# The per-head softmax chain on undivided exponentials, with more TensorE fillers and new instruction orders

**Profile.** The page is one execution under the profiler, slowest core; times in us unless marked ns, Lnnn a source line. Parts: engine busy times, 40 slices in busy tenths (PEclk is TensorE's granted clock), DMA queues, the critical chain, the costliest instruction groups (busy, mean ns, idle before and its releaser), DMA issues.

```text
span 173.4 us, 3283 instructions; the slowest of 8 cores (171.0 to 173.4 us)
## 1 busy us (share of the span) xinstructions
PE 145.6 (84%) x1014; PEld 99.8 (58%) x1014; DVE 143.9 (83%) x231; ACT 87.8 (51%) x117; POOL 50.2 (29%) x61
## 2 busy tenths in 40 slices
PE   6988978888989899989887797977795899898990
PEld 5866756565765677655654464536463466546540
DVE  0547978999999999999997998999996686694952
ACT  2024388599868756354690698657017006035230
POOL 0001020320026063452008076003932630806600
PEclk9995799999999999999999999999997899999999
DMA  4999990000001233221340016222116236204044
GB/s 136 261 306 323 331 330 30 2 0 0 4 0 31 60 100 89 83 75 56 85 191 4 2 33 219 83 86 103 49 41 247 73 95 214 87 10 189 0 189 189
...
## 3 DMA queue, kind: packets, MB, share of 16 engines
...
...
## 4 chain that ended last, share of the span: by engine, by line
PE 27%; ACT 20%; issue 19%; DVE 19%; DMA 7%; POOL 4%; DVEq 1%; SPq 0%; ACTq 0%; POOLq 0%
PE w_unit L390 9%; DVE g L761 7%; PE out_unit L473 4%; ACT g L551 4%; DMA early_sb<-in_first 4%; ACT cum L535 4%; POOL w L615 3%; PE out_unit L464 3%; ACT g L547 3%; PE head_ps L327 3%; ACT w L526 3%; ACT cum L531 3%; DVE cum L679 3%; DVE cum L664 2%; DVE w L769 2%
## 5 line engine op out<-in xcount | busy, mean ns | idle before, releaser
L615 POOL TENSOR_TENSOR w<-w,g 128x799 f32<-128x799 f32 (+1 forms) x15 | 28.0, 1880 | 35.6 <-ACT g L551 35.1
L761 DVE TENSOR_TENSOR_SCAN g<-scan_unit,g 128x800 f32<-128x800 f32 x16 | 29.6, 1847 | 4.0 <-PE scan_unit L430 3.8
L390 PE MATMUL w_unit<-x,wa_scaled 128*128 128x512 f32 (+1 forms) x64 | 26.8, 544 | 6.7 <-ACT w L526 3.1
L547 ACT ACTIVATE g<-g 128x1600 f32<-128x1600 f32 (+2 forms) x10 | 12.7, 1268 | 30.6 <-DVE g L761 30.6
L327 PE MATMUL head_ps<-idle 128*128 128x224 f32 x92 | 23.7, 402 | 1.8 <-DVE idle L630 1.6
L520 ACT ACTIVATE g<-w_unit,bias_w 128x800 f32<-128x800 f32 x16 | 14.8, 924 | 19.6 <-PE w_unit L390 13.3
L430 PE MATMUL scan_unit<-stack,sel 96*128 96x100 bf16 (+2 forms) x288 | 17.8, 204 | 6.8 <-DVE g L761 3.5
L430 PEld LDWEIGHTS scan_unit<-stack,sel 96*128 96x128 bf16 x288 | 14.7, 98 | 14.4 <-issue 12.1
L651 DVE BATCH_NORM_STATS2 bn<-x 128x6 f32<-128x400 f32 x32 | 16.1, 563 | 8.1 <-DMA x<-in_x 8.1
L464 PE MATMUL out_unit<-x,residual 128*128 128x512 f32 (+2 forms) x48 | 20.2, 546 | 2.2 <-DVE w L769 2.0
L390 PEld LDWEIGHTS w_unit<-x,wa_scaled 128*128 128x128 f32 x64 | 11.7, 200 | 17.3 <-issue 17.1
...
## 6 DMA issues: line engine op xcount, KB each, us to landing
...
```

The lines of the kernel that those rows point to most:

```text
L390: last = nc.tensor.matmul(w_unit[:, lo:hi], wa_scaled[n][:, :], xt[n][:, h * HALF + lo:h * HALF + hi], start=True, stop=True)
L547: act.activation(cut(gt[n], h), cut(gt[n], h), ACT.Ln, scale=LN_SCALE).then_inc(lng_done, halves(h))
L615: pool.tensor_tensor(cut(wt[n], h), cut(wt[n], h), cut(gt[n], h), ALU.mult).then_inc(y_done, 1)
L761: dve.tensor_tensor_scan(half(gt[n], h), scan_unit[:, 0:HALF], half(gt[n], h), gt[n][:, HALF - 1:HALF] if h else 1.0, ALU.mult, ALU.add).t ...
```

**Old kernel.**

| what | value |
|---|---|
| median of 3 runs | 175.39 us (174.72 to 175.63) |
| profiled execution | 174.94 us |
| its span on the slowest core (core 2) | 173.4 us (cores 171.0 to 173.4) |
| TensorE busy | 145.6 us, 84% |
| VectorE busy | 143.9 us, 83% |
| ScalarE busy | 87.8 us, 51% |
| GpSimd busy | 50.2 us, 29% |
| granted TensorE clock, median of each die | 0.975 and 0.980 |

**Reference program.**

```
# h = group-normalised x (32 groups); each of 8 heads has hd = 16 channels; T*V = 1600 places
w      = conv1x1(h, Wa) + ba                      # 128 channels x 1600
w_sq   = w * w
normed = w_sq / max(cumsum(w_sq), 1e-12) + denom_bias
tmp    = sum over hd of normed, times temp        # 8 heads x 1600
Pi     = softmax(tmp, over the 1600 places)
dots   = cumsum(w_sq * Pi) / (cumsum(Pi) + 1e-8)
y      = -(w * Pi) / (1 + dots)
out    = x + relu(conv1x1(y, Wp) + bp + h)
```

**Change tried.** The exponentials E are no longer divided by their sum. TensorE writes one row of 102 columns into PSUM: the sum of everything before the stretch (with the 1e-8 folded into the matrix `before`) less the last value ahead, that last value, and E itself. VectorE scans this row, multiplies it floored by its own scan, takes the reciprocal and makes the inverse row. The sum reaches the result as a scale inside the Ln of g, after a ScalarE copy (sigma) into SBUF. Five VectorE steps per image go (rsum, the three lines of p, and the first column of U). The constants get two more 128x128 matrices. TensorE has 102 fillers for 78, with new places for them, and all five orders are written anew. `FINE` is empty, so each image still has two scan steps. The ScalarE, GpSimd and SyncE lists and the declarations are left out here.

```diff
@@ -41,8 +41,9 @@
 FLOOR = 2.0 ** -64
 LN_SCALE = 2.0 ** -32
 FLT_MAX = 3.0e38
-MATRICES = ["ident", "same", "before", "shift"]
-EARLY_PARTS = [C, C, C, 3, 3 + SIXTEENTHS]
+G_START = 1 / FLOOR
+MATRICES = ["ident", "same", "before", "shift", "unshift", "share"]
+EARLY_PARTS = [C, C, C, 3, 2 + SIXTEENTHS]
 LATE_PARTS = [C] * len(MATRICES) + [PER_QUARTER * ROWS, C, PER_QUARTER * C]
 EARLY_COLS, LATE_COLS = sum(EARLY_PARTS), sum(LATE_PARTS)

...
     "PE": """
-        busyh.0.11 onehot.0 onehot.1 mean.0 var.0 busyh.0.2 wide.0.0 bias.0 mean.1 busyh.0.2 wide.0.1 var.1
-        busyh.0.6 wide.1.0 busyh.0.1 bias.1 busyh.0.1 mean.2 busyh.0.2 var.2 wide.1.1 bias.2 busyh.0.1 heads.0
-        wide.2.0 mean.3 busyh.1.1 var.3 wide.2.1 bias.3 rmax.0 busyh.1.6 wide.3.0 busyh.1.2 heads.1 busyz.2
-        mean.4 sums.0 wide.3.1 var.4 rmax.1 busyz.3 wide.4.0 heads.2 sums.1 wide.4.1 rmax.2 busyz.5 sums.2
-        wide.5.0 heads.3 inv.0.0 busyz.5 rho.0.0 busyz.2 rmax.3 busyh.4.3 inv.0.1 busyh.4.3 heads.4 rho.0.1
-        bias.4 rmax.4 sums.3 res.0.0 inv.1.0 proj.0.0 sums.4 rho.1.0 res.0.1 wide.5.1 inv.1.1 proj.0.1 rho.1.1
-        wide.6.0 busyh.5.3 inv.2.0 res.1.0 rho.2.0 busyh.5.2 heads.5 zero.1.0.1 inv.2.1 rmax.5 proj.1.0 rho.2.1
-        wide.6.1 res.1.1 inv.3.0 proj.1.1 sums.5 wide.7.0 rho.3.0 res.2.0 proj.2.0 inv.3.1 wide.7.1 heads.6
-        res.2.1 proj.2.1 rmax.6 rho.3.1 res.3.0 inv.4.0 zero.3.0.3 sums.6 zero.3.0.1 heads.7 rho.4.0 proj.3.0
-        rmax.7 inv.4.1 res.3.1 rho.4.1 proj.3.1 sums.7 inv.5.0 res.4.0 rho.5.0 res.4.1 inv.5.1 proj.4.0 proj.4.1
-        rho.5.1 res.5.0 res.5.1 inv.6.0 zero.5.1.2 rho.6.0 zero.5.1.4 inv.6.1 proj.5.0 rho.6.1 proj.5.1 res.6.0
-        inv.7.0 res.6.1 rho.7.0 zero.6.1.4 inv.7.1 proj.6.0 rho.7.1 proj.6.1 res.7.0 proj.7.0 res.7.1 proj.7.1
+        busyh.0.12 mean.0 var.0 busyh.0.3 wide.0.0 onehot.0 onehot.1 bias.0 busyh.0.1 mean.1 busyh.0.1 var.1
+        wide.0.1 bias.1 busyh.0.5 wide.1.0 mean.2 busyh.0.4 wide.1.1 var.2 busyh.0.3 heads.0 wide.2.0 bias.2
+        rmax.0 busyh.1.10 wide.2.1 mean.3 busyh.1.4 wide.3.0 var.3 heads.1 sums.0 busys.0.0.2 wide.3.1
+        busys.0.0.6 rmax.1 wide.4.0 busys.0.0.5 bias.3 sums.1 busys.0.0.1 heads.2 mean.4 busys.0.0.1 wide.4.1
+        var.4 busys.0.0.3 rmax.2 wide.5.0 sums.2 inv.0.0 bias.4 heads.3 rho.0.0 res.0.0 zero.0.0.2 inv.0.1
+        zero.0.0.4 heads.4 rho.0.1 rmax.3 zero.0.0.1 proj.0.0 inv.1.0 rmax.4 sums.3 res.0.1 rho.1.0 sums.4
+        wide.5.1 inv.1.1 proj.0.1 wide.6.0 rho.1.1 busyh.5.7 inv.2.0 busyh.5.1 res.1.0 rho.2.0 busyh.5.1 heads.5
+        zero.1.0.2 inv.2.1 rmax.5 proj.1.0 rho.2.1 busyh.6.2 wide.6.1 sums.5 inv.3.0 res.1.1 proj.1.1 rho.3.0
+        wide.7.0 busyh.6.4 inv.3.1 busyh.6.2 res.2.0 rho.3.1 proj.2.0 heads.6 wide.7.1 res.2.1 proj.2.1 inv.4.0
+        rmax.6 busyh.7.2 rho.4.0 busyh.7.1 res.3.0 proj.3.0 sums.6 inv.4.1 heads.7 res.3.1 rho.4.1 proj.3.1
+        rmax.7 inv.5.0 busyo.4.1.2 res.4.0 rho.5.0 res.4.1 sums.7 inv.5.1 proj.4.0 rho.5.1 proj.4.1 busyh.8.1
+        inv.6.0 busyh.8.2 res.5.0 rho.6.0 res.5.1 zero.5.0.1 inv.6.1 proj.5.0 rho.6.1 proj.5.1 res.6.0 inv.7.0
+        res.6.1 rho.7.0 zero.6.0.6 inv.7.1 proj.6.0 rho.7.1 proj.6.1 res.7.0 proj.7.0 res.7.1 proj.7.1
     """,
...
     "DVE": """
-        stats.0 stats.1 mr.0 const.0 stats.2 cum.0.0 stats.3 cum.0.1 mr.1 ratio.0.0 stats.4 cum.1.0 mr.2
-        ratio.0.1 stats.5 max.0 cum.1.1 cum.2.0 mr.3 maxs.0 stats.6 maxh.0 cum.2.1 ebias.0 ratio.1 stats.7
-        ratio.2 rsum.0 max.1 p.0 maxs.1 d.0 cum.3.0 u.0 maxh.1 ru.0 ebias.1 invrow.0 cum.3.1 max.2 rsum.1 maxs.2
-        p.1 cum.4.0 maxh.2 d.1 ebias.2 u.1 ratio.3 ru.1 rsum.2 invrow.1 p.2 cum.4.1 d.2 b.0.0 u.2 max.3 ru.2
-        maxs.3 invrow.2 scan.0.0 maxh.3 ratio.4 b.0.1 ebias.3 mr.4 max.4 maxs.4 scan.0.1 rsum.3 maxh.4 p.3
-        ebias.4 d.3 u.3 b.1.0 ru.3 final.0.0 invrow.3 scan.1.0 cum.5.0 rsum.4 b.1.1 cum.5.1 scan.1.1 final.0.1
-        b.2.0 p.4 ratio.5 scan.2.0 max.5 d.4 maxs.5 b.2.1 u.4 maxh.5 ru.4 ebias.5 final.1.0 scan.2.1 cum.6.0
-        invrow.4 cum.6.1 b.3.0 rsum.5 final.1.1 p.5 scan.3.0 d.5 ratio.6 final.2.0 cum.7.0 max.6 cum.7.1 maxs.6
-        b.3.1 final.2.1 maxh.6 scan.3.1 ebias.6 u.5 ratio.7.0 ru.5 ratio.7.1 rsum.6 invrow.5 p.6 b.4.0 d.6 max.7
-        u.6 maxs.7 scan.4.0 final.3.0 maxh.7 b.4.1 ebias.7 ru.6 invrow.6 scan.4.1 final.3.1 rsum.7 b.5.0 p.7 d.7
-        scan.5.0 u.7 ru.7 b.5.1 invrow.7 final.4.0 final.4.1 scan.5.1 b.6.0 scan.6.0 b.6.1 final.5.0 scan.6.1
-        final.5.1 b.7.0 scan.7.0 b.7.1 final.6.0 scan.7.1 final.6.1 y.7.1 final.7.0 final.7.1
+        stats.0 stats.1 mr.0 const.0 stats.2 mr.1 cum.0.0 stats.3 cum.0.1 cum.1.0 ratio.0.0 ratio.0.1 cum.1.1
+        max.0 mr.2 maxs.0 stats.4 maxh.0 stats.5 cum.2.0 ebias.0 ratio.1 cum.2.1 stats.6 cum.3.0 max.1 ratio.2
+        maxs.1 cum.3.1 d.0 maxh.1 u.0 ebias.1 ru.0 mr.3 invrow.0 stats.7 d.1 ratio.3 max.2 cum.4.0 u.1 maxs.2
+        ru.1 maxh.2 invrow.1 ebias.2 cum.4.1 mr.4 d.2 b.0.0 u.2 ru.2 scan.0.0 invrow.2 ratio.4 b.0.1 max.3
+        maxs.3 max.4 scan.0.1 maxs.4 maxh.3 ebias.3 final.0.0 b.1.0 maxh.4 d.3 ebias.4 u.3 ru.3 invrow.3
+        scan.1.0 d.4 cum.5.0 b.1.1 cum.5.1 scan.1.1 final.0.1 b.2.0 ratio.5 scan.2.0 max.5 u.4 maxs.5 ru.4 b.2.1
+        invrow.4 maxh.5 ebias.5 final.1.0 scan.2.1 cum.6.0 d.5 b.3.0 u.5 cum.6.1 ru.5 scan.3.0 invrow.5
+        final.1.1 b.3.1 ratio.6 scan.3.1 final.2.0 max.6 cum.7.0 maxs.6 cum.7.1 b.4.0 final.2.1 maxh.6 scan.4.0
+        ebias.6 ratio.7.0 ratio.7.1 final.3.0 b.4.1 d.6 max.7 u.6 maxs.7 ru.6 scan.4.1 invrow.6 final.3.1 b.5.0
+        maxh.7 ebias.7 scan.5.0 d.7 b.5.1 u.7 ru.7 scan.5.1 invrow.7 final.4.0 b.6.0 final.4.1 scan.6.0 b.6.1
+        final.5.0 scan.6.1 final.5.1 b.7.0 scan.7.0 b.7.1 final.6.0 scan.7.1 final.6.1 y.7.1 final.7.0 final.7.1
     """,
...
@@ -122,6 +125,16 @@
 def finals(n, h, on_act):

     return 2 * sum((i in FINAL_ON_ACT) == on_act for i in range(n)) + h + 1
+
+
+def scan_steps(n):
+
+    return 4 if n in FINE else 2
+
+
+def before_step(n, q):
+
+    return sum(scan_steps(i) for i in range(n)) + q


 def half_before(n, h):
@@ -257,11 +270,8 @@
         y_dve, one_hot_done = sem("y_dve"), sem("one_hot_done")
         qmax_done, qspread_done, qmax_ps, rmax_done, ebias_done = (
             sem("qmax_done"), sem("qspread_done"), sem("qmax_ps"), sem("rmax_done"), sem("ebias_done"))
-        e_done, sums_ps, rsum_done, d_start_done, p_done, p_before_done, d_done = (
-            sem("e_done"), sem("sums_ps"), sem("rsum_done"), sem("d_start_done"), sem("p_done"), sem("p_before_done"),
-            sem("d_done"))
-        u_done, ru_done, u_first_done, rho_done, inv_done = (
-            sem("u_done"), sem("ru_done"), sem("u_first_done"), sem("rho_done"), sem("inv_done"))
+        e_done, sums_ps, sigma_done, d_done = sem("e_done"), sem("sums_ps"), sem("sigma_done"), sem("d_done")
+        u_done, ru_done, rho_done, inv_done = sem("u_done"), sem("ru_done"), sem("rho_done"), sem("inv_done")
         rest_done, lo_done = sem("rest_done"), sem("lo_done")
         parts_out = [sem(f"parts_out{n}") for n in range(N)]
         stacked = [sem(f"stacked{n}") for n in range(N)]
@@ -346,6 +356,25 @@

                 for _ in range(times):
                     one(out_unit[:, 0:BUSY], idle[:, 0:C], idle[:, :])
+
+            def busy_in_scan(n, q, times):
+
+                if n or q:
+                    pe.wait_ge(g_done, before_step(n, q))
+                for _ in range(times):
+                    one(scan_unit[:, 0:BUSY], idle[:, 0:C], idle[:, :])
+
+            def busy_in_wide(n, h, times):
+                if n or h:
+                    pe.wait_ge(wsq_done, 2 * n + h)
+                    pe.wait_ge(w_done, 2 * n + h)
+                for _ in range(times):
+                    one(w_unit[:, 0:BUSY], idle[:, 0:C], idle[:, :])
+
+            def busy_before_residual(n, h, times):
+                free_for_z(n, h)
+                for _ in range(times):
+                    one(z_unit(n, h)[:, 0:BUSY], idle[:, 0:C], idle[:, :])

             def add_zero(n, h, times):

@@ -398,7 +427,7 @@
                 elif n >= 2:

                     pe.wait_ge(inv_done, n - 1)
-                    pe.wait_ge(u_first_done, n - 1)
+                    pe.wait_ge(sigma_done, n - 1)
                 pe.wait_ge(ratio_done, upto(n, 1))
                 for q in range(PER_QUARTER):
                     for j in range(4):
@@ -415,51 +444,64 @@
             def sums(n):

                 pe.wait_ge(e_done, n + 1)
-                one(soft_at(n, SIXTEENTHS, SIXTEENTHS + 1), mat["same"], esum[:, n:n + 1])
-                one(soft_at(n, SIXTEENTHS + 1, SIXTEENTHS + 2), mat["before"], esum[:, n:n + 1])
-                one(soft_at(n, SIXTEENTHS + 2, SIXTEENTHS + 3), mat["shift"], E[:, n % 2, SIX - 1:SIX]).then_inc(sums_ps, 1)
-
-            def spread(n, which, h, done):
-
-                for j in (2 * h, 2 * h + 1):
-                    for q in range(PER_QUARTER):
```

(192 more changed lines are left out.)

14 lines of the change are left out of this document (10 added, 4 removed).

**Outcome.** The kernel now needs 1.2% less time.

The changed kernel takes 173.28 us (median) beside 175.51 us: a ratio of 0.9882, with an interval of 0.9843 to 0.9921, so about 2.1 us less where 5 us were forecast. The profiled execution took 173.52 us, its slowest core (core 1) 172.0 us; the others lie between 168.4 and 171.1 us.

A forecast was written before the change was run, and what follows sets the result against it. The prediction took VectorE to bound the kernel where the change acts; 4.5 us of freed steps plus 1.5 us of stack wait less 1 us of costs gave 5 us, so 170.4 us, range 166.5 to 174.0 us.

The forecast's parts named there:

- The sum of VectorE's steps: Small VectorE chain: about 0.8 us per image, 6.4 us over eight, 5.6 us net, some 4.5 us before the tail.
- VectorE bounds the kernel there, so its time comes through: Before the loose tail, VectorE busy 19.48 of 20 us from 40 to 60 us: some 4.5 us should come through.
- The wait for image 5's stack: In the tail TensorE waited 1.98 us; an earlier inverse row for image 5 was to bring 1.5 us back.
- The rival: TensorE fillers ahead of wide products, heads and sums delay VectorE's chain, freed time becomes waiting: about 177.5 us; slower 0.10.
- the 1 us that the forecast set against its gain: 24 more TensorE fillers, an identity matmul and ScalarE copy per image, 128 KB more constants ahead of input: 1 us lost.

**Why the prediction was right in its direction and wrong in its size.**

- **The main cause of the small gain.** The kernel got 2.1 us faster (ratio 0.9882) instead of the forecast 5 us because the last stretch took the lead back (5.2 us at the second half of image 5's scan, 2.9 us at the next scan, on cores with a full clock): the scans now reach image 6 before its stack (the rows that TensorE spreads over the channels) has landed. In the changed kernel an 800 KB store stands ahead of the last two of the three parts of image 6 on the one DMA queue; the last part takes 6.08 us to land, TensorE idles 1.89 to 2.47 us on all eight cores, and on six of them its clock then falls to the lower level (1.2 GHz) for a while. With nothing changed but two stores put behind the stacks of images 6 and 7, no core waited there, all eight kept the upper level from 130 to 150 us, and the kernel took 168.2 us (ratio 0.9632), 4.4 us less. The same move in the kernel before the change brought nothing (1.0031): there the stack had landed 1.4 us before TensorE came to it (core 1), so the change laid this cost bare. The Trainium skill, "DMA: Bandwidth & Descriptors", section "Two DMAs through the same engine are not ordered", says that descriptors of one queue on one engine start in order; the trace fits this, as the stack, which waits for the parts, was issued 2.45 us earlier once the store stood behind them (135.30 and 132.85 us).

- **The sum of VectorE's steps was right, what comes through of it was not.** Five short steps per image were priced at 5.6 us net, of which 4.5 us should come through ahead of the tail. VectorE's busy time did fall by 5.4 us (143.9 to 138.5 us). But in the first 104 us it worked 3.04 us less and came to the scan of image 3 only 0.5 us earlier, on cores with a full clock (2.4 GHz) there: the step "VectorE bounds the kernel there, so its time comes through" failed. Putting five spare steps back into the new orders cost 2.4 us (ratio 1.0017; 1.4 us at the last scan on a core that kept its clock), so that is what the freed time was worth: about half of the 4.5 us. In the old orders it was worth nothing on a core with a full clock (last scan from the first 95.3 us, before 94.7 us). What VectorE waited for instead in the first 104 us was not isolated.

- **Neither part makes the gain alone.** The new chain in the old orders took 177.2 us (1.0151), slower than before; the new orders with five spare steps came to a ratio of 1.0017. The scans' lead over the kernel before is 6.0 us at the second half of image 3, but most of that is work that the new order puts off, two running sums of image 7 of 1.8 to 1.9 us each above all; at the second half of image 4, when both kernels have made these, it is 2.7 us, and at the last scan 2.8 us. The forecast had priced the new orders at one wait alone.

- **The wait for image 5's stack.** It was forecast to come back with 1.5 us, and this term failed: the wait did go on all eight cores, but the wait for image 6's stack took its place (1.95 us before, 2.07 us after, on two cores with a full clock). On such cores the kernel before takes 32.69 us from the second half of image 4's scan to the last scan, the changed kernel 32.63 us, and 30.50 us with the two stores moved. The forecast looked at the one wait that the trace showed, and not at the stack that landed next with a margin of 1.4 us; nor did it have a term for the clock, which had fallen behind that wait on six of eight cores.

- **The rival.** More fillers on TensorE were named as the strongest way to a slower kernel, 177.5 us. It did not happen: without the 20 fillers of the two new kinds the kernel took 179.9 us (ratio 1.0296), with a granted clock of 0.73 and 0.59 from 40 to 60 and 60 to 80 us on its slowest core, where the changed kernel had 1.00. What TensorE's order cost in the first 100 us beside that was not isolated, nor was the 1 us that the forecast set against its gain for fillers, copy and constants.
